# Deformable convolution and expert layer on eight cores: a new order of sampling, and expert sums split between VectorE and GpSimd

## The chip, the cores and the metric

One Trainium2 chip, 8 cores. Each core computes one image of the batch of 8 and needs nothing from the others. The metric is the device time in microseconds of the slowest core. Three runs of the kernel before took 64.34, 64.37 and 64.52 us; their median is 64.37 us.

## The reference

For each image x of 64 channels and 16x16 pixels:

```python
x = x + deform_conv(ln_c(x))              # 8 groups of channels, 3x3 taps
t = to_tokens(x)                          # 256 tokens of 64 channels
t = t + experts(ln_t(t))                  # 16 experts, the best 2 weighted
x = from_tokens(t)

# deform_conv
off  = conv3x3(x, w_off)                  # 2 offsets per tap and group
attn = softmax(conv3x3(x, w_attn), taps)  # 1 weight per tap and group
samp = bilinear(x, base + off)            # 4 neighbours, 0 outside
out  = einsum('bgnkhw,bgkhw,ognk->bohw', samp, attn, w_out) + b_out

# experts
dispatch = top-2 of softmax(x @ gate_w + gate_b), renormalized
hidden = silu(x @ w1[e]) * (x @ w2[e])    # 64 -> 128
out = sum over e of dispatch[e] * (hidden @ w3[e])
```

All data is float32.

## The kernel before, in words

The 256 tokens of a core lie in two tiles of 128 partitions. Five engines run lists of their own, written out by hand, and meet at semaphores; there is no planner. What an engine does next is the order of the calls in its list (SP from line 293, GpSimd from 309, VectorE from 388, ScalarE from 683, TensorE from 826).

**Front.** SP loads x_tok first (L295), then wxl, then the expert weights. ScalarE's queue loads wp, the positions and the constants cst (L685 to L687). VectorE takes the statistics (L398), GpSimd the power -0.5 (L331), VectorE the normalized x; TensorE transposes it (L838) after 20 warm-up matmuls (L831) that use no real data. TensorE then makes the position convolutions (`conv_pos`, `conv_xl`) and gathers overlapping windows of the image by selection (L879) into PSUM bank 3, which ScalarE copies to SBUF (`copy_windows`, L769).

**Sampling.** Bilinear sampling is a product: a weight of four rows times sixteen columns per sample, times a window of the image. The 9 taps of the two tiles make 18 units; two units are a group, so there are 9 groups. VectorE makes the row factors (`rows`, L431 to L451, in three chunks a, b, c; `row_weights`, L467, in pieces). GpSimd makes column distances (`col_distances`, L343, three parts per tile), of which ScalarE makes ramps (`abs_columns` L752, `hat_columns` L760). ScalarE also copies the second tile's centres px out of PSUM (`copy_centres`, L775). `build` (L275) multiplies row and column factors to the weights wgt: on GpSimd for the groups in `POOL_GROUPS` (2, 5, 7, 8), on VectorE for the rest. Per unit, TensorE transposes the weights (`transposes`, L897), ScalarE copies them out of PSUM (`evacuate`, L725, three buffers), and TensorE multiplies them with the windows (`window_products`, L914, 16 products of two passes). Of the five windows, ScalarE copies the first one's result (`first_window`, L717) and VectorE overwrites it by the others where a sample is beyond a row (`pick`, L522, four dependent instructions per group). Products of group n wait for the picks of group n - 2, as they reuse PSUM banks.

**Tail of the convolution.** Per tile, TensorE transposes the samples (`tail_transposes` L928, `tail_last` L938), ScalarE copies them (L730, L735), TensorE makes the output convolution (`tail_conv`, L948). VectorE adds the residual and normalizes (`residual_norm`, L532 to L546, GpSimd the power at L364); TensorE transposes y (`y_transpose`, L954), ScalarE copies it (`y_first`, L741).

**Experts.** The gate product (L960) is followed by the routing on VectorE (`route`, 13 short steps; GpSimd one power, L370). For each quad of four experts: TensorE makes h1 and h2 (`hidden`, L979), ScalarE the silu (L816), VectorE the multiply (`hidden`, L641), TensorE the output product (`expert_out`, L993), and VectorE adds it (`add_experts`, L655 and L660): four instructions of 64 columns in two interleaved chains, and after the fourth quad a sum of the two chains (L665), which SP stores. There are four quads per tile, eight steps. The list of VectorE's calls in the expert part stands at L667 to L681, TensorE's at L1016 to L1030.

## Time and profile before

| | |
|---|---|
| median of three runs | 64.37 us (64.34 to 64.52) |
| the profiled execution's own time | 64.19 us |
| its span, core 3 | 62.1 us (61.5 to 62.1 over the cores) |
| PE, matmul busy | 50.1 us (81%), 803 instructions |
| DVE (VectorE) busy | 45.7 us (74%), 173 instructions |
| ACT (ScalarE) busy | 30.1 us (49%), 67 instructions |
| POOL (GpSimd) busy | 17.6 us (28%), 30 instructions |
| mean granted TensorE clock | 0.972 to 0.999 over the cores |

The span runs from the core's first to its last instruction; the device time has 2.1 us more. Busy PE time is modelled and overlaps between matmuls. PEld is TensorE's weight load. The granted clock is a share of 2.4 GHz, so 0.50 is 1.2 GHz. Where a row ends in brackets, the engine was idle before it for so many microseconds, and the name behind the arrow is what released it.

### The profile page before, as it was taken

To read this page: it belongs to the slowest core of one execution; us is meant where nothing else is said; L and a number is where in the kernel's file an instruction comes from. 1 tells how busy PE (TensorE), PEld (TensorE's weight loads), DVE (VectorE), ACT (ScalarE), POOL (GpSimd) and SP (SyncE) were. 2 spreads that over 40 slices of the span, in tenths; PEclk is the share of its full clock that TensorE was granted. 3 is DMA by queue.
4 is the path that set the end of the run, shared out by engine and by line. 5 is a ranking of instruction groups with operands and counts; after the bars stand their busy time and mean duration, and the time that the engine had idled before them with its cause. 6 is when DMAs were issued, how large, how long until landed. Compare 5 with 4: busy or idle time off the path is not lost.

```text
span 62.1 us, 2057 instructions; the slowest of 8 cores (61.5 to 62.1 us)
## 1 busy us (share of the span) xinstructions
PE 50.1 (81%) x803; PEld 42.6 (68%) x803; DVE 45.7 (74%) x173; ACT 30.1 (49%) x67; POOL 17.6 (28%) x30
## 2 busy tenths in 40 slices
PE   3996999526997999996999699999965997959400
PEld 2664899304985887885898588896944986849300
DVE  4544789989959799569534474789977499998870
ACT  0520306793929999799975536138031333032000
POOL 5119105600699109409950012030011003000000
PEclk9999999997569999999999999999999999999999
DMA  0792399893000000000000000000000000000000
GB/s 0 171 154 89 63 253 222 173 309 116 1 5 0 11 0 0 0 0 16 0 0 0 0 11 0 0 0 0 11 0 0 0 0 11 5 21 0 0 0 21
DMA packets 1553, 2.58 MB, mean 42 GB/s; under 512 B 772, under 2 KB 1160, under 8 KB 1416
## 3 DMA queue, kind: packets, MB, share of 16 engines
q1 hardware_dynamic: 1248, 2.25, 15.6%
q10 hardware_dynamic: 296, 0.21, 1.3%
q8 instruction: 6, 0.10, 0.6%
q14 instruction: 3, 0.02, 0.1%
HBM read 2.39 MB, written 0.07 MB: 40 GB/s over the span
## 4 chain that ended last, share of the span: by engine, by line
PE 43%; DVE 28%; issue 11%; ACT 11%; POOL 4%; POOLq 0%; DVEq 0%; ACTq 0%
PE banks L914 16%; PE banks L897 13%; DVE acc L660 6%; PE banks L979 5%; DVE hid L641 5%; ACT wgt_t L725 4%; ACT silu L816 3%; DVE wgt L275 2%; DVE samp L522 2%; PE banks L858 1%; PE banks L948 1%; POOL rstd L331 1%; PE banks L993 1%; DVE hrow L443 1%; DVE beyond L431 1%
## 5 line engine op out<-in xcount | busy, mean ns | idle before, releaser
L522 DVE COPY_PREDICATED samp<-beyond,banks 128x128 f32<-128x128 uint32 x36 | 10.9, 302 | 6.2 <-ACT samp L717 5.3
L897 PE MATMUL banks<-ident,wgt 128*128 128x128 f32 x72 | 10.6, 289 | 3.4 <-ACT win L769 1.7
L914 PE MATMUL banks<-win,wgt_t 128*64 128x80 f32 x288 | 13.0, 248 | 0.0
L725 ACT ACTIVATE wgt_t<-banks 128x512 f32<-128x512 f32 x18 | 10.6, 592 | 5.1 <-PE banks L897 3.1
L914 PEld LDWEIGHTS banks<-win,wgt_t 128*64 128x64 f32 x288 | 11.5, 147 | 1.6 <-issue 1.0
L897 PEld LDWEIGHTS banks<-ident,wgt 128*128 128x128 f32 x72 | 8.0, 145 | 5.1 <-DVE wgt L275 2.1
L816 ACT ACTIVATE silu<-banks 128x512 f32<-128x512 f32 x8 | 4.8, 598 | 10.2 <-PE banks L979 10.2
L275 POOL TENSOR_TENSOR wgt<-wrow,hcol 128x1024 f32<-128x1024 f32 x4 | 7.7, 1929 | 5.3 <-ACT hcol L760 5.3
L979 PE MATMUL banks<-y_ch,w12s 64*128 64x128 f32 x128 | 9.0, 283 | 0.1
L979 PEld LDWEIGHTS banks<-y_ch,w12s 64*128 64x128 f32 x128 | 7.7, 187 | 0.6 <-issue 0.2
L993 PE MATMUL banks<-w3s,hid 128*64 128x64 f32 x128 | 5.5, 228 | 1.9 <-DVE hid L641 1.9
L343 POOL TENSOR_TENSOR hcol<-px,cst 128x384 f32<-128x384 f32 (+1 forms) x5 | 4.3, 882 | 7.9 <-ACT px L775 4.3
L993 PEld LDWEIGHTS banks<-w3s,hid 128*64 128x64 f32 x128 | 4.4, 137 | 3.0 <-DVE hid L641 2.6
L641 DVE TENSOR_TENSOR hid<-silu,banks 128x512 f32<-128x512 f32 x8 | 5.5, 683 | 1.2 <-ACT silu L816 1.2
L275 DVE TENSOR_TENSOR wgt<-banks,hcol 128x512 f32<-128x512 f32 (+1 forms) x7 | 6.2, 915 | 0.1
L660 DVE SCALAR_TENSOR_TENSOR acc<-banks,disp,acc 128x64 f32<-128x64 f32 x28 | 6.1, 276 | 0.0
L831 PE MATMUL banks<-warm 128*128 128x256 bf16 x25 | 4.8, 368 | 1.1 <-DVE warm L390 1.1
L831 PEld LDWEIGHTS banks<-warm 128*128 128x128 bf16 x25 | 3.2, 133 | 2.2 <-DVE warm L390 1.1
L752 ACT ACTIVATE hcol<-hcol 128x384 f32<-128x384 f32 (+2 forms) x6 | 3.1, 517 | 2.9 <-DVE hcol L504 2.9
L364 POOL TENSOR_TENSOR rstd<-var_eps,minus_half 128x1 f32<-128x1 f32 x2 | 1.1, 550 | 10.3 <-DVE var_eps L542 10.3
L717 ACT ACTIVATE samp<-banks 128x128 f32<-128x128 f32 x9 | 2.5, 278 | 1.6 <-PE banks L914 1.6
L370 POOL TENSOR_TENSOR gexp<-euler,gdif 128x1 f32<-128x1 f32 x2 | 1.1, 547 | 7.6 <-DVE gdif L565 7.6
(100 smaller groups left out, 57.7 us busy)
## 6 DMA issues: line engine op xcount, KB each, us to landing
w12s<-in_w SPq DMA_DIRECT2D x2, 512.0 KB, 6.3
w3s<-in_w SPq DMA_DIRECT2D x1, 512.0 KB, 9.0
wxl<-in_w_xl SPq DMA_DIRECT2D x1, 360.0 KB, 4.6
wp<-in_w_pos ACTq DMA_DIRECT2D x1, 180.0 KB, 3.0
wo<-in_w_out SPq DMA_DIRECT2D x1, 160.0 KB, 6.9
x_tok<-in_x SPq DMA_DIRECT2D x1, 64.0 KB, 2.8
out_tokens<-result SPq DMA_DIRECT2D x2, 32.0 KB, 1.5
cst<-in_small ACTq DMA_DIRECT2D x1, 20.0 KB, 4.2
```

Of the source, the lines that this page charges most:

```text
L275: return eng.tensor_tensor(wgt[n % WGT_BUFS][:, lo:hi], row_factors(units[0], units[-1] + 1).unsqueeze(3).broadcast_to(shape), hcol[:, s, ...
L343: nc.gpsimd.tensor_tensor(hcol[:, SAMPLES * j + lo:SAMPLES * j + hi, :], px[:, j, lo:hi].unsqueeze(2).broadcast_to(shape), col_no.unsqueez ...
L522: nc.vector.copy_predicated(samp[:, 2 * n:2 * n + 2].rearrange("p u g c -> p (u g) c"), past[:, 2 * G * n:2 * G * (n + 1), v - 1].unsqueez ...
L641: nc.vector.tensor_tensor(hid[q % 2][:], silu[q % 2][:], banks[:, H2_BANK + q % 2, :], ALU.mult).then_inc(s_hid, 1)
L660: nc.vector.scalar_tensor_tensor(acc[:, j, e % 2], src, disp[:, j, e:e + 1], x1[:, j] if e == 0 else acc[:, j, e % 2], ALU.mult, ALU.add). ...
L725: nc.scalar.activation(wgt_t[u % 3][:], banks[:, TR_BANK + u % 2, :] .rearrange("p (a t) -> p a t", a=PAIRS), ACT.Copy).then_inc(s_ev, 1)
L816: nc.scalar.activation(silu[q % 2][:], banks[:, H1_BANK + q % 2, :], ACT.Silu).then_inc(s_silu, 1)
L831: nc.tensor.matmul(banks[:, MM_BANK, 0:2 * P], warm[:, 0:P], warm[:, 0:2 * P], start=True, stop=True)
L897: last = nc.tensor.transpose(banks[:, TR_BANK + u % 2, P * a:P * (a + 1)], wgt[n % WGT_BUFS][:, g:g + 2].rearrange("p g r w -> p (g r w)") ...
L914: last = nc.tensor.matmul(slots[half, :, 0:CW], wgt_t[u % 3][:, a, half], win[:, a], start=True, stop=True)
L979: last = nc.tensor.matmul(banks[:, bank + q % 2, P * i:P * (i + 1)], w12[rows, e, :], y_ch[rows, j], start=True, stop=True)
L993: last = nc.tensor.matmul(banks[half, EO_BANK + q % 2, C * i:C * (i + 1)], hid[q % 2][:, tokens], w3s[:, QUAD * (q % QUADS) + i, :], start ...
```

## The change

- ScalarE's queue issues positions and cst ahead of wp.
- The windows are gathered in PSUM bank 5; ScalarE copies them ahead of the row factors, and TensorE waits for the copies at the first products, not at the second unit's transposes. The second tile's centres are copied ahead of the first evacuations.
- Four warm-up matmuls stand behind the convolutions, and four behind the first two units' transposes.
- Group 3's weights are built by GpSimd, not by VectorE. GpSimd makes the second part of the second tile's column distances ahead of group 2, the third behind group 3. VectorE builds group 6 ahead of picks 2 and 3, and group 4 ahead of pick 1.
- wgt_t has four buffers, not three.
- The chunk b's first step goes behind the softmax start; row-weight pieces are cut so that group 3's has a piece of its own.
- Pick 8 goes ahead of the first routing steps; the last tail copy of tile 0 goes ahead of one evacuation.
- For six of the eight quads VectorE makes one instruction of 128x256 that scales the four expert outputs by the gate, and GpSimd adds the results over quads, adds the residual x1, and sums four columns of experts into base. The last quad of each tile is added to base by four dependent instructions. The last quad of the second tile is made in two steps of two experts each.
- The second tile's normalization goes ahead of the first scaling, its transpose of y one step later.

Lines that only move are shown in their new order.

```diff
+EXPERT_STEPS = tuple((0, QUAD * q, QUAD) for q in range(QUADS)) + ((1, 0, 4), (1, 4, 4), (1, 8, 4), (1, 12, 2), (1, 14, 2))
+WHOLE = {0: (0, 1, 2), 1: (4, 5, 6)}
-WARM = (20, 5)
+WARM = (20, 5, 4, 4)
+EVAC_BUFS = 4
-WROW_PIECES = ((0, 2), (2, 4), (4, 6), (6, 9), (9, 10), (10, 12), (12, 14), (14, 18))
-POOL_GROUPS = (2, 5, 7, 8)
+WROW_PIECES = ((0, 2), (2, 4), (4, 6), (6, 8), (8, 9), (9, 10), (10, 12), (12, 14), (14, 18))
+POOL_GROUPS = (2, 3, 5, 7, 8)
-        POS_BANKS, XL_BANKS, IMG_BANK, WIN_BANK = (0, 6), (1, 7), 2, 3
+        POS_BANKS, XL_BANKS, IMG_BANK, WIN_BANK = (0, 6), (1, 7), 2, 5
...
             col_distances(1, 0)
+            col_distances(1, 1)
             build(2)
-            col_distances(1, 1)
+            build(3)
             col_distances(1, 2)
             build(5)
             first_shares()
             build(7)
             build(8)
+            def add_scaled(q):
+                j = EXPERT_STEPS[q][0]
+                pool.wait_ge(s_acc, expert_reads(q + 1))
+                if q == WHOLE[j][2]:
+                    pool.wait_ge(s_total, 3 * j + 2)
+                nc.gpsimd.tensor_tensor(total[:, j], total[:, j], scaled[q % 2][:], ALU.add).then_inc(s_total, 1)
+            def add_residual(j):
+                pool.wait_ge(s_total, 3 * j + 1)
+                pool.wait_ge(s_norm2[j], NORM2["x1"])
+                nc.gpsimd.tensor_tensor(total[:, j, 0], total[:, j, 0], x1[:, j], ALU.add).then_inc(s_total, 1)
+            def sum_total(j):
+                pool.wait_ge(s_total, 3 * j + 3)
+                nc.gpsimd.tensor_tensor(pair_sum[:, j], total[:, j, 0:2], total[:, j, 2:4], ALU.add).then_inc(s_sum, 1)
+                pool.wait_ge(s_sum, 2 * j + 1)
+                nc.gpsimd.tensor_tensor(base[:, j], pair_sum[:, j, 0], pair_sum[:, j, 1], ALU.add).then_inc(s_sum, 1)
             token_deviation(0)
             gate_exp(0)
             token_deviation(1)
+            add_scaled(1)
+            add_residual(0)
+            add_scaled(2)
+            sum_total(0)
             gate_exp(1)
+            add_scaled(5)
+            add_residual(1)
+            add_scaled(6)
+            sum_total(1)
...
-            rows("b", "beyond")
             first_columns()
             soft(0, "amax")
             soft(0, "ash")
-            for step in ("count", "trow", "drow"):
+            for step in ("beyond", "count", "trow", "drow"):
                 rows("b", step)
...
             pick(0)
-            build(3, group_units(3))
...
-            pick(1)
             build(4, (8,))
             build(4, (9,))
+            pick(1)
+            build(6, group_units(6))
             pick(2)
             pick(3)
-            build(6, group_units(6))
...
             pick(7)
+            pick(8)
             for step in route_steps[:ROUTE["gdif"]]:
                 route(0, step)
-            pick(8)
...
+            def scale_experts(q):
+                j, first, n = EXPERT_STEPS[q]
+                dve.wait_ge(s_eo, q + 1)
+                dve.wait_ge(s_route[j], ROUTE["disp"])
+                if q == 5:
+                    dve.wait_ge(s_total, 1)
+                if q == 6:
+                    dve.wait_ge(s_total, 3)
+                dst = total[:, j] if q == WHOLE[j][0] else scaled[q % 2][:]
+                nc.vector.tensor_tensor(
+                    dst, banks[:, EO_BANK + q % 2, 0:QUAD * C].rearrange("p (i c) -> p i c", c=C),
+                    disp[:, j, first:first + n].unsqueeze(2).broadcast_to([P, QUAD, C]), ALU.mult).then_inc(s_acc, 1)
+            def finish_experts(q):
+                j, first, n = EXPERT_STEPS[q]
+                dve.wait_ge(s_eo, q + 1)
+                for i in range(n):
+                    e = first + i
+                    k = e - (E - QUAD)
+                    if k == 0:
+                        dve.wait_ge(s_sum, 2 * j + 2)
+                        before = base[:, j]
                     else:
+                        dve.wait_ge(s_acc, expert_reads(q) + i)
+                        before = partial[:, j, k - 1]
+                    after = result[:, j] if k == QUAD - 1 else partial[:, j, k]
+                    nc.vector.scalar_tensor_tensor(after, banks[:, EO_BANK + q % 2, C * i:C * (i + 1)],
+                                                   disp[:, j, e:e + 1], before, ALU.mult, ALU.add).then_inc(s_acc, 1)
+            hidden(0)
+            for step in route_steps[ROUTE["gdif"]:]:
+                route(0, step)
+            hidden(1)
+            for step in ("x1", "stats", "moments", "eps"):
+                residual_norm(1, step)
+            scale_experts(0)
+            residual_norm(1, "y")
+            hidden(2)
+            scale_experts(1)
+            hidden(3)
+            scale_experts(2)
+            for step in route_steps[:ROUTE["hot1"]]:
+                route(1, step)
+            hidden(4)
+            finish_experts(3)
+            for step in route_steps[ROUTE["hot1"]:]:
+                route(1, step)
+            hidden(5)
+            scale_experts(4)
+            hidden(6)
+            scale_experts(5)
+            hidden(7)
+            scale_experts(6)
+            hidden(8)
+            finish_experts(7)
+            finish_experts(8)
...
-            act.dma_start(wp[:], w_pos).then_inc(s_wp, 16)
             act.dma_start(img_c[C:C + GRID, :], positions).then_inc(s_grid, 16)
             act.dma_start(cst[:], small).then_inc(s_cst, 16)
+            act.dma_start(wp[:], w_pos).then_inc(s_wp, 16)
...
             hat_columns(0, 0)
+            copy_windows()
             row_weights("b")
             abs_columns(0, 1)
             hat_columns(0, 1)
+            copy_centres()
             evacuate(0)
-            copy_windows()
             evacuate(1)
-            copy_centres()
             abs_columns(0, 2)
             hat_columns(0, 2)
+            abs_columns(1, 0)
             first_window(0)
             evacuate(2)
             evacuate(3)
+            hat_columns(1, 0)
...
                     evacuate(2 * n + 2)
+                    if n == 6:
+                        tail_last(0)
                     evacuate(2 * n + 3)
...
             conv_xl(1)
+            keep_warm(WARM[2])
...
-                if u == 1:
-                    pe.wait_ge(s_win, 2)
...
             def window_products(n):
+                if n == 0:
+                    pe.wait_ge(s_win, 2)
...
             transposes(0)
             transposes(1)
+            keep_warm(WARM[3])
...
-            for q in range(TILES * QUADS):
+            for q in range(len(EXPERT_STEPS)):
                 hidden(q)
                 if q == 1:
                     tail_transposes(1)
                     tail_last(1)
                 if q == 3:
-                    gate_logits(1)
+                    y_transpose(1)
                 if q >= 1:
                     expert_out(q - 1)
                 if q == 1:
                     tail_conv(1)
-                if q == 2:
-                    y_transpose(1)
+                if q == 3:
+                    gate_logits(1)
```

The multiplies, silus and products take their width from `EXPERT_STEPS`; `expert_reads` counts the VectorE instructions that have read expert outputs.

## Rows read from the trace of the kernel before

**Rows 1.** Chain of work that ended last: shares of the span by engine
```profile
PE 43%; DVE 28%; issue 11%; ACT 11%; POOL 4%; POOLq 0%; DVEq 0%; ACTq 0%
```

**Rows 2.** DMA issues: tile, queue, count, KB, us from issue to landing
```profile
wp<-in_w_pos ACTq DMA_DIRECT2D x1, 180.0 KB, 3.0
x_tok<-in_x SPq DMA_DIRECT2D x1, 64.0 KB, 2.8
```

**Rows 3.** Order of time, front: start us, us, engine, line, operation
```profile
0.74 0.41 ACTq L685 DMA_DIRECT2D wp<-in_w_pos  x1
...
3.53 0.35 DVE L398 BATCH_NORM_STATS2 stats<-x_tok 128x6 f32<-128x64 f32 x2 [0.93 <-DMA x_tok<-in_x]
...
5.63 0.49 PE L838 MATMUL banks<-ident,xn 128*128 128x128 f32 x2 [0.50 <-DVE xn L406]
...
6.69 0.60 PE L858 MATMUL banks<-wp,img_a 128*64 128x72 f32 x12
```

**Rows 4.** Order of time, TensorE, first groups
```profile
14.51 0.76 PE L897 MATMUL banks<-ident,wgt 128*128 128x128 f32 x4 [1.72 <-ACT win L769]
15.21 2.40 PE L914 MATMUL banks<-win,wgt_t 128*64 128x80 f32 x32
...
19.31 1.12 PE L897 MATMUL banks<-ident,wgt 128*128 128x128 f32 x8 [0.34 <-ACT wgt_t L725]
20.36 1.33 PE L914 MATMUL banks<-win,wgt_t 128*64 128x80 f32 x32
```

**Rows 5.** Busy time by stretch: PE, PEld, DVE, ACT, POOL, PEclk, DMA share, GB/s
```profile
15.00:15.50 0.50, 0.50 (x6) 0.29 (x6) 0.47 (x3) 0.19 (x1) 0.00 (x0) 0.50 0.06 8
```

**Rows 6.** Order of time, VectorE, ScalarE and GpSimd, towards group 2
```profile
10.83 0.39 DVE L443 TENSOR_TENSOR hrow<-banks,cst 128x224 f32<-128x224 f32 x1
...
12.61 0.63 ACT L760 ACTIVATE hcol<-hcol 128x512 f32<-128x512 f32 x1
...
15.81 0.23 ACT L775 ACTIVATE px<-banks 128x72 f32<-128x72 f32 x1
...
16.11 0.84 POOL L343 TENSOR_TENSOR hcol<-px,cst 128x384 f32<-128x384 f32 x1 [4.27 <-ACT px L775]
```

**Rows 7.** Order of time, TensorE, where later stages begin
```profile
29.35 1.09 PE L897 MATMUL banks<-ident,wgt 128*128 128x128 f32 x8 [0.56 <-DVE wgt L275]
...
35.06 0.80 PE L948 MATMUL banks<-wo,samp_t 128*64 128x64 f32 x20 [0.53 <-ACT samp_t L735]
...
40.06 2.06 PE L979 MATMUL banks<-y_ch,w12s 64*128 64x128 f32 x32
...
47.34 0.33 PE L954 MATMUL banks<-ident,y_tok 128*128 128x128 f32 x1 [1.28 <-DVE y_tok L546]
...
49.43 1.16 PE L979 MATMUL banks<-y_ch,w12s 64*128 64x128 f32 x16
```

**Rows 8.** Order of time, VectorE and GpSimd, picks, a build, and the end
```profile
22.05 1.31 DVE L522 COPY_PREDICATED samp<-beyond,banks 128x128 f32<-128x128 uint32 x4
...
23.24 1.93 POOL L275 TENSOR_TENSOR wgt<-wrow,hcol 128x1024 f32<-128x1024 f32 x1 [2.81 <-ACT hcol L760]
...
24.45 1.31 DVE L522 COPY_PREDICATED samp<-beyond,banks 128x128 f32<-128x128 uint32 x4
...
55.82 0.68 DVE L641 TENSOR_TENSOR hid<-silu,banks 128x512 f32<-128x512 f32 x1
56.42 0.85 DVE L660 SCALAR_TENSOR_TENSOR acc<-banks,disp,acc 128x64 f32<-128x64 f32 x4
...
60.01 0.23 DVE L665 TENSOR_TENSOR result<-acc 128x64 f32<-128x64 f32 x1
```

**Rows 9.** Groups of instructions by shape: count, busy us, mean ns
```profile
L660 DVE SCALAR_TENSOR_TENSOR acc<-banks,disp,acc 128x64 f32<-128x64 f32 x28 | 6.1, 276 | 0.0
...
L504 DVE TENSOR_TENSOR hcol<-banks,cst 128x256 f32<-128x256 f32 x1 | 0.4, 416 | 0.0
L357 POOL TENSOR_TENSOR samp<-samp,arec 128x128 f32<-128x128 f32 x1 | 0.4, 413 | 0.0
```

More of the change, by code:

```diff
@@ L148, in block_kernel @@
         wgt = [sb(f"wgt{i}", [P, 2 * G, ROWS, W]) for i in range(WGT_BUFS)]
-        wgt_t = [sb(f"wgt_t{i}", [P, PAIRS, P]) for i in range(3)]
+        wgt_t = [sb(f"wgt_t{i}", [P, PAIRS, P]) for i in range(EVAC_BUFS)]
         samp = sb("samp", [P, UNITS, G, CG])
@@ L177, in block_kernel @@
         hid = [sb(f"hid{i}", [HID, QUAD * P]) for i in range(2)]
[L178 removed]
+        scaled = [sb(f"scaled{i}", [P, QUAD, C]) for i in range(2)]
+        total = sb("total", [P, TILES, QUAD, C])
+        pair_sum = sb("pair_sum", [P, TILES, 2, C])
+        base = sb("base", [P, TILES, C])
+        partial = sb("partial", [P, TILES, QUAD - 1, C])
         result = sb("result", [P, TILES, C])
         banks = ctx.enter_context(nc.psum_tensor("banks", [P, 8, 512], F32))
[L183 removed]
+        POS_BANKS, XL_BANKS, IMG_BANK, WIN_BANK = (0, 6), (1, 7), 2, 5
         TROW_COLS = slice(SAMPLES, 2 * SAMPLES)
@@ L288, in wait_build, with expert_reads @@
                 eng.wait_ge(s_tr, 2 * (n - WGT_BUFS + 1))
+        def expert_reads(steps):
+            return sum(1 if q in WHOLE[j] else n for q, (j, _, n) in enumerate(EXPERT_STEPS[:steps]))
         def group_units(n):
@@ L681, in _ @@
-            add_experts(TILES * QUADS - 1)
+                width = P * EXPERT_STEPS[q][2]
+                nc.vector.tensor_tensor(hid[q % 2][:, 0:width], silu[q % 2][:, 0:width],
+                                        banks[:, H2_BANK + q % 2, 0:width], ALU.mult).then_inc(s_hid, 1)
+            def scale_experts(q):
+                j, first, n = EXPERT_STEPS[q]
+                dve.wait_ge(s_eo, q + 1)
+                dve.wait_ge(s_route[j], ROUTE["disp"])
[7 more added lines that the diff above has]
+                    disp[:, j, first:first + n].unsqueeze(2).broadcast_to([P, QUAD, C]), ALU.mult).then_inc(s_acc, 1)
@@ L815, in gate_hidden @@
                     act.wait_ge(s_hid, q - 1)
-                nc.scalar.activation(silu[q % 2][:], banks[:, H1_BANK + q % 2, :], ACT.Silu).then_inc(s_silu, 1)
-            for q in range(TILES * QUADS):
+                width = P * EXPERT_STEPS[q][2]
+                nc.scalar.activation(silu[q % 2][:, 0:width], banks[:, H1_BANK + q % 2, 0:width],
+                                     ACT.Silu).then_inc(s_silu, 1)
+            for q in range(len(EXPERT_STEPS)):
                 gate_hidden(q)
@@ L913, in window_products @@
                         for half in HALVES:
-                            last = nc.tensor.matmul(slots[half, :, 0:CW], wgt_t[u % 3][:, a, half], win[:, a],
+                            last = nc.tensor.matmul(slots[half, :, 0:CW], wgt_t[u % EVAC_BUFS][:, a, half], win[:, a],
                                                     start=True, stop=True)
@@ L963, in hidden @@
             def hidden(q):
-                j = q // QUADS
+                j, first, n = EXPERT_STEPS[q]
                 if q == 0:
@@ L975, in hidden @@
                     pe.wait_ge(s_hid, q - 1)
-                for i in range(QUAD):
-                    e = QUAD * (q % QUADS) + i
+                for i in range(n):
                     for rows, bank in ((slice(0, C), H1_BANK), (slice(C, P), H2_BANK)):
-                        last = nc.tensor.matmul(banks[:, bank + q % 2, P * i:P * (i + 1)], w12[rows, e, :],
+                        last = nc.tensor.matmul(banks[:, bank + q % 2, P * i:P * (i + 1)], w12[rows, first + i, :],
                                                 y_ch[rows, j], start=True, stop=True)
@@ L983, in expert_out @@
             def expert_out(q):
+                j, first, n = EXPERT_STEPS[q]
                 pe.wait_ge(s_hid, q + 1)
@@ L988, in expert_out @@
                 if q >= 2:
-                    pe.wait_ge(s_acc, QUAD * (q - 1))
-                for i in range(QUAD):
+                    pe.wait_ge(s_acc, expert_reads(q - 1))
+                for i in range(n):
                     for half in HALVES:
@@ L1016, in _ @@
             gate_logits(0)
-            for q in range(TILES * QUADS):
+            for q in range(len(EXPERT_STEPS)):
                 hidden(q)
```

69 lines of the change are left out of this document (17 added, 52 removed).

## The prediction

> **What bounds the kernel now.** I read the chain of work that ended last first, then TensorE in order of time, then the engines that it waits for. Along the chain TensorE has 43%, VectorE 28%, and no other engine above 11% [rows 1]: the group stage hangs on TensorE, the expert stage on both in turn. So I follow TensorE's starts through five stages and ask at each what holds it.
>
> In the front the first statistics wait 0.93 us for x_tok, and TensorE idles 0.50 us ahead of its first transposes [rows 3]; the 180 KB of wp are issued beside x_tok and land in about the same time, 3.0 against 2.8 us [rows 2].
>
> Ahead of the groups TensorE waits 1.72 us for the windows before its second unit of transposes [rows 4]. Behind those waits its granted clock falls to 0.50, which is 1.2 GHz [rows 5], and the first 32 window products take 2.40 us where the next 32 take 1.33 at 2.4 GHz [rows 4]. Group 2's transposes start at 19.31, group 6's at 29.35 after a wait of 0.56 for VectorE's build, the expert products at 40.06, the second tile's at 49.43 after a wait of 1.28 for y_tok, and the last result is written at 60.24 [rows 4, 7, 8].
>
> **The change, stage by stage.** *Front.* wp moves behind positions and cst on ScalarE's queue, so x_tok loses its rival. The gain lies between 0 and 0.50, since TensorE's idle time is only 0.50 and the statistics could come 0.93 earlier [rows 3]. I take 0.45: two loads landing together says that they shared the engines. What it delays is wp itself: wanted at 6.69 now, issued at 0.74 [rows 3] and landed 3.0 later [rows 2]. Two issues of this kind go ahead of it, about 1 us, so it lands near 4.7; with 0.50 taken off the demand the margin is over a microsecond. **-0.45.**
>
> *Up to group 2's transposes.* The windows' copies go ahead of the row factors in ScalarE, into another bank, so the second unit's transposes no longer wait; the 1.72 goes. Eight warm-up matmuls go into the holes; they cost nothing, as TensorE waits there anyway. If the clock stays up, the products cost 1.33, not 2.40. What is late next is GpSimd's group 2. Its chain: the row distances end at 10.83 + 0.39 = 11.22, the second column ramp 12.61 + 0.63 = 13.24, thus 2.02 later [rows 6]. Moving "beyond" of the second chunk behind the softmax start makes the row distances about 0.1 later (an instruction of that width, near the row's 0.39, now stands between, while those it was in front of come earlier): ramp at 13.34. The copy of the centres, 0.23, now follows at once instead of at 15.81: 13.5. GpSimd then makes two column distances, not one, ahead of the build: 2 x 0.84, and 1.93 for the build [rows 6, 8] give 17.1, and with the weight load 17.2, against 19.31 [rows 4]. TensorE's own path (first evacuation near 13.9, two units of products, 1.33, four units' transposes) is there sooner. **-2.1.** If the clock falls as before, 1.07 more for the products.
>
> *Groups 2 to 6.* Transposes and products of one group take 20.36 - 19.31 + 1.33, less a few hundredths of overlap: some 2.3 [rows 4]. Four groups are 9.15, against 29.35 - 19.31 = 10.04 [rows 4, 7]. For that nothing may be late: group 3's build leaves VectorE for GpSimd, where a group costs 1.93 [rows 8], and group 6's moves ahead of two picks. GpSimd ends group 3 at 17.1 + 1.9 = 19.0, and it is wanted at 17.2 + 2.3 = 19.5: half a microsecond of cover. By the same counting VectorE's picks keep 0.3 or so ahead of the products that reuse their banks. Fourth evacuation buffer: no price. **-0.9**, bounds 0 and -1.1.
>
> *Groups 6 to the experts.* The evacuation of the last tail block moves ahead of one more group evacuation, which takes away the 0.53 that the output convolution waited [rows 7]; but pick 6 is still in front of the residual on VectorE, so the transpose of y now waits near 0.4. Pick 8 goes ahead of the routing; the routing comes later, under the first expert quad. **-0.2**, bounds 0 and -0.5.
>
> *Experts, first tile.* The normalization of the second tile goes ahead of the scaling, and TensorE's transpose of y one quad later, so the 1.28 goes [rows 7]. New waits: the gate product behind ScalarE's copy of y, 0.2, and some 0.3 from the denser order. **-0.8**, bounds -0.3 and -1.2.
>
> *Experts, second tile.* Each quad's four adds, 0.85 together [rows 8], become one scaling of 128x256 from PSUM; the row of that shape from PSUM is 0.42 [rows 9]. But the fourth quads now have four adds in one dependent chain, each 0.276 [rows 9] and a hop, 4 x 0.30 = 1.2. Up to the multiply of the seventh quad, at 55.82 [rows 8], VectorE saves 0.43 for one quad and 0.23 for the final sum, pays 0.35 for a chain, and has its fifth multiply ready when the silu is, as half the routing now runs in an earlier wait (some half a microsecond, an estimate): 0.8 less. Behind it stands GpSimd: add of 256 (between 0.41 at 128 [rows 9] and 0.84 at 384 [rows 6]; midway, 0.63), sum of 128 at 0.41, sum of 64 near 0.3 (an estimate on the same line; bounds 0 and 0.41), then four adds. Product 0.6 (an estimate, near half the 1.16 of a quad's hidden products at 49.43 [rows 7]), scaling 0.42, GpSimd 1.35 with hops 0.1, adds 1.2: 3.7, and 0.5 for the half quad's hidden products in front. Before, 60.24 - 56.50 = 3.74 [rows 8]. So 0.5 is given back. **-0.3**, bounds +0.3 and -0.8. The reshaped sums themselves earn little; the order does.
>
> GpSimd works here where VectorE did. By the rows one build costs 1.93 there, and the add of 256 is 0.63 by interpolation. The Trainium skill (GPSIMD Engine Reference, section 3.1) measures tensor_tensor at 1.96 times VectorE's time; by that the add would be 0.82, an estimate, and the sum 0.2 higher. The trace does not bear that ratio out: 0.63 against the 0.42 of VectorE's same shape is 1.5. The sum goes by the rows.
>
> Sum: 0.45 + 2.1 + 0.9 + 0.2 + 0.8 + 0.3 = 4.75. The profiled execution took 64.19 (span 62.1, 2.1 around it); 64.19 - 4.75 = 59.44. The median of the runs is 0.18 higher: **59.6**.
>
> **Rivals.** *x_tok is not sooner.* The loads share engines later instead, or the fixed time of a load rules; then 59.6 + 0.45 = 60.05. Against it: the two loads that land together [rows 2].
>
> *The clock falls all the same.* Before it fell TensorE had done convolutions, idled, and done four transposes [rows 4, 5]; between the new warm-up matmuls and the first products it still has short holes and transposes. The products then cost 1.07 more, of which GpSimd's chain hides a little: 0.9, so 60.5.
>
> *The end waits for GpSimd.* If its adds cost what 384 columns do (0.84, and 0.41 for each small one), the end and one place before come 0.3 to 0.5 later: 60.0.
>
> *Slower: GpSimd stops VectorE.* Groups 2, 3 and 5 on GpSimd, 3 x 1.93 = 5.8 nearly in one row, lie beside the densest stretch of picks and builds. If VectorE stood still during them, with 0.3 to 0.5 of cover, 5.4 would be lost: 59.6 + 5.4 = 65.0. It decides from a stall of 4.8, five sixths of those builds. Against it: four picks beside a GpSimd build (23.24 to 25.17) took 1.31, and four with GpSimd idle 1.31 [rows 8]. The Trainium skill (GPSIMD Engine Reference, section 1) says that the engines share SBUF interfaces, with contention for two SBUF inputs or a two-port mode; the picks, builds and scalings here mostly have one operand in PSUM.
>
> *The change does not do what it says:* an order that leaves a wait as long as the ones removed, back within 0.3% (about what a measurement of this kernel can tell from no change): 64.4.
>
> **How the numbers follow.** Forecast 0.60; x_tok not sooner 0.15; clock 0.12; end on GpSimd 0.08; GpSimd stops VectorE 0.03; nothing 0.02. Faster has the first four, 0.95; same 0.02; slower 0.03. The range goes from the stage bounds taken partly together (0.7 more gain: 58.9) to the clock rival with one of the other two rivals' 0.45 and a little of the stage bounds: 61.2.
>
> **What would show it.** In the changed profile: first transposes 0.4 to 0.5 sooner; granted clock near 1.00 from 14 to 18; group 2's transposes near 16.7; no TensorE hole over 0.3 up to group 6; the expert products near 36.3; at the end GpSimd's three adds between the last scaling and four adds of 0.28 on VectorE. Wrong if the clock row shows 0.50 again, if picks exceed 0.33 beside GpSimd's builds, or if TensorE waits for group 3.

## The result and the profile after

The changed kernel takes 60.50 us (median of four runs, 60.34 to 60.76), the kernel before 64.36 us beside it (64.10 to 64.52). The ratio is 0.941 [0.936, 0.945], a gain of 3.9 us. The profiled execution took 60.47 us; its slowest core is core 6. The forecast was 59.6 us, a gain of 4.75. Four of the six stages came as worked out or a little better; the first and the last did not, and they more than make up the difference.

The page after: its head, the busy times of the engines, and the chain that ended last by engine (compare [rows 1]).

```profile
span 58.7 us, 2075 instructions; the slowest of 8 cores (58.1 to 58.7 us)
...
PE 49.8 (85%) x811; PEld 42.4 (72%) x811; DVE 42.7 (73%) x154; ACT 29.9 (51%) x68; POOL 24.6 (42%) x41
...
PE 35%; DVE 30%; DMA 9%; ACT 8%; issue 7%; POOL 4%; ACTq 2%; POOLq 1%; DVEq 0%
```

TensorE is busy for 49.8 us where it was for 50.1, in 3.4 us less span. GpSimd has seven us more. A DMA with 9% of the chain is new. The DMA issues of after (compare [rows 2]) and TensorE in order of time (compare [rows 3, 4, 7]) say which:

```profile
wp<-in_w_pos ACTq DMA_DIRECT2D x1, 180.0 KB, 5.4
x_tok<-in_x SPq DMA_DIRECT2D x1, 64.0 KB, 2.1
```

```profile
5.30 0.63 PE L906 MATMUL banks<-ident,xn 128*128 128x128 f32 x2
...
7.13 0.60 PE L926 MATMUL banks<-wp,img_a 128*64 128x72 f32 x12 [0.54 <-DMA wp<-in_w_pos]
...
14.66 1.33 PE L983 MATMUL banks<-win,wgt_t 128*64 128x80 f32 x32 [0.31 <-ACT wgt_t L789]
...
17.69 1.09 PE L964 MATMUL banks<-ident,wgt 128*128 128x128 f32 x8 [0.68 <-ACT wgt_t L789]
...
45.30 0.37 PE L1047 MATMUL banks<-y_ch,w12s 64*128 64x128 f32 x1
```

The first convolution waits for wp, which nothing waited for before, although x_tok lands in 2.1 us where it took 2.8. The first 32 products take 1.33 us where they took 2.40, as the granted clock is now full in the stretch that held 0.50 [rows 5]. Busy time by stretch, columns as in [rows 5] (the first row is taken up at the end):

```profile
3.75:4.75 1.00, 1.00 (x7) 0.70 (x5) 0.28 (x2) 0.00 (x0) 1.00 (x3) 1.00 0.00 0
...
15.00:18.00 3.00, 2.32 (x40) 1.99 (x36) 2.86 (x10) 2.91 (x9) 3.00 (x3) 1.00 0.09 27
```

The starts of the stages, before (core 3, [rows 3, 4, 7, 8]) and after (core 6), and what each stage changed by, the change of its start taken off that of its end:

| up to the start of | before | after | stage | forecast |
|---|---|---|---|---|
| first convolution | 6.69 | 7.13 | +0.44 | -0.45 |
| group 2's transposes | 19.31 | 17.69 | -2.06 | -2.1 |
| group 6's transposes | 29.35 | 26.81 | -0.92 | -0.9 |
| expert products | 40.06 | 37.04 | -0.48 | -0.2 |
| second tile's products | 49.43 | 45.30 | -1.11 | -0.8 |
| end of the last result | 60.24 | 56.79 | +0.68 | -0.3 |

The table sets the slowest core of one profile against the slowest of the other. Over all eight cores the first convolution starts at 6.30 to 7.18 us before (median 6.68) and at 6.50 to 7.13 after (median 6.88), so by the medians the front lost 0.2, not 0.44. From there to the end of the last result every core of the changed kernel takes 49.65 to 49.71 us: the front decides which core is the slowest. In the kernel before that stretch is 53.55 to 53.63 us on four cores and 52.91 to 52.96 on the other four (0, 1, 6, 7), whose granted clock stayed at 1.00 up to group 2. TensorE of core 1 before the change:

```profile
15.53 1.53 PE L914 MATMUL banks<-win,wgt_t 128*64 128x80 f32 x32
...
19.20 1.09 PE L897 MATMUL banks<-ident,wgt 128*128 128x128 f32 x8 [1.12 <-POOL wgt L275]
```

There the first 32 products took 1.53 us, and group 2's transposes already waited for GpSimd's build.

VectorE of after in order of time, the front, four picks, the second tile's routing and the end (compare [rows 3, 8]):

```profile
2.86 0.35 DVE L442 BATCH_NORM_STATS2 stats<-x_tok 128x6 f32<-128x64 f32 x2 [0.26 <-DMA x_tok<-in_x]
...
17.77 1.30 DVE L566 COPY_PREDICATED samp<-beyond,banks 128x128 f32<-128x128 uint32 x4
...
45.94 0.17 DVE L600 TENSOR_TENSOR logit<-banks,gb 128x16 f32<-128x16 f32 x1
...
46.35 0.49 DVE L609 TENSOR_TENSOR gdif<-top 128x1 f32<-128x1 f32 x1
...
47.03 0.36 DVE L612 CAST top_nof<-top_no 128x2 f32<-128x2 uint32 x1
47.42 0.39 DVE L616 TENSOR_TENSOR hot<-cst,top_nof 128x16 f32<-128x16 f32 x2
47.74 0.68 DVE L685 TENSOR_TENSOR hid<-silu,banks 128x512 f32<-128x512 f32 x1
...
51.28 0.68 DVE L685 TENSOR_TENSOR hid<-silu,banks 128x512 f32<-128x512 f32 x1
...
55.48 0.28 DVE L716 SCALAR_TENSOR_TENSOR partial<-banks,disp,base 128x64 f32<-128x64 f32 x1 [0.92 <-POOL base L417]
...
56.51 0.28 DVE L716 SCALAR_TENSOR_TENSOR result<-banks,disp,partial 128x64 f32<-128x64 f32 x1
```

And GpSimd's builds of groups 2 and 3, its work beside that routing, and its last three adds:

```profile
15.70 3.82 POOL L285 TENSOR_TENSOR wgt<-wrow,hcol 128x1024 f32<-128x1024 f32 x2
...
46.10 0.72 POOL L404 TENSOR_TENSOR total<-total,scaled 128x256 f32<-128x256 f32 x1 [0.18 <-DVE scaled L698]
46.91 0.46 POOL L415 TENSOR_TENSOR pair_sum<-total 128x128 f32<-128x128 f32 x1
47.45 0.34 POOL L417 TENSOR_TENSOR base<-pair_sum 128x64 f32<-128x64 f32 x1
...
53.72 0.72 POOL L404 TENSOR_TENSOR total<-total,scaled 128x256 f32<-128x256 f32 x1 [0.21 <-DVE scaled L698]
54.52 0.46 POOL L415 TENSOR_TENSOR pair_sum<-total 128x128 f32<-128x128 f32 x1
55.05 0.32 POOL L417 TENSOR_TENSOR base<-pair_sum 128x64 f32<-128x64 f32 x1
```

Two things are to be seen. At the end VectorE waits 0.92 us for GpSimd's base, then runs the last quad's adds in one chain: from the end of the seventh multiply (51.96) to the end of the result it is 4.83 us, and 3.74 before. And beside GpSimd's adds three short routing steps are stretched: gdif takes 0.49 us, 0.16 in the first tile, where GpSimd stands idle; the cast 0.36 against 0.17; the pair of hot 0.39 against 0.26. Each of the three ends 0.02 us after the GpSimd add beside it: 46.84 and 46.82, 47.39 and 47.37, 47.81 and 47.79.

### The profile page after: what moved, and what is told of

It reads as the page before. It is cut to its first block, busy times and chain, and to the rows that moved or that the text cites. A ratio compares the mean times of both kernels' runs of the same rounds, so it can differ in the third digit from the quotient of the medians.

```text
span 58.7 us, 2075 instructions; the slowest of 8 cores (58.1 to 58.7 us)
## 1 busy us (share of the span) xinstructions
PE 49.8 (85%) x811; PEld 42.4 (72%) x811; DVE 42.7 (73%) x154; ACT 29.9 (51%) x68; POOL 24.6 (42%) x41
## 4 chain that ended last, share of the span: by engine, by line
PE 35%; DVE 30%; DMA 9%; ACT 8%; issue 7%; POOL 4%; ACTq 2%; POOLq 1%; DVEq 0%
PE banks L983 17%; PE banks L964 11%; DMA wp<-in_w_pos 9%; DVE hid L685 5%; DVE samp L566 4%; DVE partial L716 3%; ACT wgt_t L789 3%; PE banks L1062 2%; POOL rstd L378 2%; PE banks L926 1%; DVE scaled L698 1%; POOL total L404 1%; DVE gdif L609 1%; PE banks L1047 1%; DVE hrow L487 1%
## 5 line engine op out<-in xcount | busy, mean ns | idle before, releaser
L983 PE MATMUL banks<-win,wgt_t 128*64 128x80 f32 x288 | 11.9, 236 | 0.3 <-ACT wgt_t L789 0.3
L983 PEld LDWEIGHTS banks<-win,wgt_t 128*64 128x64 f32 x288 | 10.5, 137 | 1.8 <-issue 1.2
L883 ACT ACTIVATE silu<-banks 128x512 f32<-128x512 f32 (+1 forms) x9 | 5.0, 550 | 10.8 <-PE banks L1047 9.7
L285 POOL TENSOR_TENSOR wgt<-wrow,hcol 128x1024 f32<-128x1024 f32 x5 | 9.6, 1933 | 1.3 <-ACT hcol L824 1.1
L899 PE MATMUL banks<-warm 128*128 128x256 bf16 x33 | 6.5, 368 | 1.1 <-DVE warm L434 1.1
L685 DVE TENSOR_TENSOR hid<-silu,banks 128x512 f32<-128x512 f32 (+1 forms) x9 | 5.6, 622 | 1.4 <-ACT silu L883 1.4
L899 PEld LDWEIGHTS banks<-warm 128*128 128x128 bf16 x33 | 4.2, 133 | 2.6 <-DVE warm L434 1.1
L404 POOL TENSOR_TENSOR total<-total,scaled 128x256 f32<-128x256 f32 x4 | 2.9, 726 | 5.9 <-DVE scaled L698 5.9
L285 DVE TENSOR_TENSOR wgt<-banks,hcol 128x512 f32<-128x512 f32 (+1 forms) x6 | 5.0, 863 | 0.1
L816 ACT ACTIVATE hcol<-hcol 128x384 f32<-128x384 f32 (+2 forms) x6 | 3.1, 518 | 3.2 <-DVE hcol L548 3.2
L824 ACT ACTIVATE hcol<-hcol 128x384 f32<-128x384 f32 (+2 forms) x6 | 3.1, 522 | 0.1
```

The costliest lines, as they stand in the source:

```text
L285: return eng.tensor_tensor(wgt[n % WGT_BUFS][:, lo:hi], row_factors(units[0], units[-1] + 1).unsqueeze(3).broadcast_to(shape), hcol[:, s, ...
L404: nc.gpsimd.tensor_tensor(total[:, j], total[:, j], scaled[q % 2][:], ALU.add).then_inc(s_total, 1)
L685: nc.vector.tensor_tensor(hid[q % 2][:, 0:width], silu[q % 2][:, 0:width], banks[:, H2_BANK + q % 2, 0:width], ALU.mult).then_inc(s_hid, 1)
L883: nc.scalar.activation(silu[q % 2][:, 0:width], banks[:, H1_BANK + q % 2, 0:width], ACT.Silu).then_inc(s_silu, 1)
L899: nc.tensor.matmul(banks[:, MM_BANK, 0:2 * P], warm[:, 0:P], warm[:, 0:2 * P], start=True, stop=True)
L983: last = nc.tensor.matmul(slots[half, :, 0:CW], wgt_t[u % EVAC_BUFS][:, a, half], win[:, a], start=True, stop=True)
```

## The experiments

Times are medians; each ratio is against the kernel before on the same chip. Two kernels differ where their intervals part. Two figures against the changed kernel are against its two medians, 60.28 and 60.50.

**The changed kernel again.** No edit; it is the base for the next three.

> The changed kernel as it is, a yardstick for the other three on the same chip. Expected 60.5 us, within 0.3.

60.28 us (60.09 to 60.56), ratio 0.939 [0.935, 0.943]. The first convolution starts between 6.08 and 6.89 over the cores, and four cores wait for wp.

**wp first again.**

```diff
+            act.dma_start(wp[:], w_pos).then_inc(s_wp, 16)
             act.dma_start(img_c[C:C + GRID, :], positions).then_inc(s_grid, 16)
             act.dma_start(cst[:], small).then_inc(s_cst, 16)
-            act.dma_start(wp[:], w_pos).then_inc(s_wp, 16)
```

> wp is issued first again on ScalarE's queue, all else as in the changed kernel. Theory (moving wp behind the small loads makes it land last and holds the first convolution): the first convolution starts at 6.3 to 6.9 on the cores and never behind wp, and the time falls by 0.1 to 0.4, to 60.1 to 60.4. Rival (the sooner x_tok is worth more than the later wp): the time rises by 0.2 to 0.5, to 60.7 to 61.0.

60.35 us (60.22 to 60.61), ratio 0.940 [0.936, 0.944]: no change. On the slowest core wp now lands 2.6 us after its issue and x_tok takes 2.4; no core waits for wp. Yet the slowest core begins its convolutions at 6.93, against 6.89. My theory, that the late wp costs 0.1 to 0.4, fell, and what the rival expected did not come either.

**wp on SP's queue, between x_tok and wxl.**

```diff
             sp.dma_start(x_tok[:], x_tokens).then_inc(s_x, 16)
+            sp.dma_start(wp[:], w_pos).then_inc(s_wp, 16)
...
-            act.dma_start(wp[:], w_pos).then_inc(s_wp, 16)
```

> wp is issued on SP's queue between x_tok and wxl, ScalarE issues only positions and cst. Theory: x_tok stays sooner by 0.5 to 0.7, wp lands before 6.0, the first convolution starts near 6.5, and the time falls by 0.3 to 0.5 to 60.0 to 60.2. Rival (wxl becomes the late load, or the front is held by the warm-up's clock): the second convolution waits for wxl instead, 60.5 as before.

60.31 us (59.88 to 60.59), ratio 0.938 [0.934, 0.943]: no change either, with x_tok at 1.9 and wp waited for nowhere. TensorE of this kernel's slowest core shows what is left:

```profile
5.30 0.64 PE L906 MATMUL banks<-ident,xn 128*128 128x128 f32 x2
5.72 1.27 PE L899 MATMUL banks<-warm 128*128 128x256 bf16 x5
6.93 0.60 PE L926 MATMUL banks<-wp,img_a 128*64 128x72 f32 x12
```

There is no wait in it. The 20 warm-up matmuls at the start end at about 5.3, and the transposes stand behind them; the next five take 1.27 us here, 0.71 on five other cores. So on the slowest cores the warm-ups themselves hold the front. The ratio, 1.8, is that of the window products at the two clock levels (2.40 and 1.33), but the profile's granted clock reads 1.00 in this stretch on all cores; why the same matmuls take 1.27 or 0.71 is not settled by it.

**No warm-ups behind the convolutions.** The eight matmuls left out use no real data.

```diff
-WARM = (20, 5, 4, 4)
+WARM = (20, 5, 0, 0)
```

> The eight warm-up matmuls behind the convolutions and behind the first transposes are taken out (they compute nothing that is used). Theory (they keep the clock): the granted clock falls to 0.50 near 14 to 18, the first 32 window products take 2.3 to 2.4 instead of 1.33, and the time rises by 0.7 to 1.2 to 61.2 to 61.7. Rival (the earlier windows alone keep the clock): clock 1.00 throughout and 60.5.

61.43 us (61.29 to 61.52), ratio 0.956 [0.951, 0.960]: 1.15 slower than the changed kernel beside it. The slowest core's stretch and its first products:

```profile
15.00:18.00 3.00, 3.00 (x28) 2.65 (x25) 2.83 (x11) 1.90 (x5) 3.00 (x3) 0.50 0.03 8
```

```profile
14.34 1.98 PE L983 MATMUL banks<-win,wgt_t 128*64 128x80 f32 x32 [0.74 <-ACT wgt_t L789]
16.25 2.56 PE L964 MATMUL banks<-ident,wgt 128*128 128x128 f32 x12
```

TensorE had waited 0.74 us for an evacuation, then begun the products; from 15 to 18 us it was granted 1.2 GHz. The products take 1.98 where they took 1.33, and the transposes behind them 0.21 us each where they took 0.14. In this execution three of the eight cores fell (mean clock 0.963 to 0.967, spans 59.5 to 59.7 us); the other five kept spans of 58.0 to 58.6. One such core sets the time.

**The old sums in the new order.** VectorE adds every quad by four instructions in two chains, GpSimd adds nothing; the order of the stage and the two pairs stay.

```diff
-            scale_experts(0)
+            add_experts(0)
...
-            finish_experts(7)
-            finish_experts(8)
+            add_experts(7)
+            add_experts(8)
```

> All as in the changed kernel, but each quad is added by VectorE as before (four instructions per quad in two chains, result as the sum of both) and GpSimd adds nothing; the last quad stays in two pairs. Theory (the reshaped sums lose at the end what they save before): up to the seventh multiply 0.4 later, behind it 0.9 sooner, so 0.3 to 0.6 less, 59.9 to 60.2. Rival (the reshaped sums are where the gain of the expert stage comes from): 61.0 or more.

59.51 us (59.47 to 59.66), ratio 0.926 [0.921, 0.930]: 0.8 to 1.0 faster than the changed kernel, more than I had expected. VectorE in order of time:

```profile
46.26 0.17 DVE L566 TENSOR_TENSOR logit<-banks,gb 128x16 f32<-128x16 f32 x1
...
46.67 0.16 DVE L575 TENSOR_TENSOR gdif<-top 128x1 f32<-128x1 f32 x1
...
47.02 0.17 DVE L578 CAST top_nof<-top_no 128x2 f32<-128x2 uint32 x1
47.22 0.26 DVE L582 TENSOR_TENSOR hot<-cst,top_nof 128x16 f32<-128x16 f32 x2
47.40 0.68 DVE L651 TENSOR_TENSOR hid<-silu,banks 128x512 f32<-128x512 f32 x1
...
51.27 0.68 DVE L651 TENSOR_TENSOR hid<-silu,banks 128x512 f32<-128x512 f32 x1
...
55.28 0.23 DVE L675 TENSOR_TENSOR result<-acc 128x64 f32<-128x64 f32 x1
```

The routing steps are short again, 1.14 us from logit to the fifth multiply, against 1.80. The seventh multiply starts at 51.27, the changed kernel's at 51.28; counted from the start of the second tile's products (45.09 here, 45.30 there) it is 6.18 us against 5.98. So of what one scaling saves over four adds, the stretched routing leaves 0.2. From the end of that multiply to the end it is 3.56 us, against 4.83. Up to the second tile's products both kernels take 38.17 us from their first convolution on, so the whole difference lies in the second tile.

**The last quad's adds start at x1, base comes last.**

```diff
-                        dve.wait_ge(s_sum, 2 * j + 2)
-                        before = base[:, j]
+                        dve.wait_ge(s_norm2[j], NORM2["x1"])
+                        before = x1[:, j]
...
+                if first + n == E:
+                    dve.wait_ge(s_acc, expert_reads(q) + n)
+                    dve.wait_ge(s_sum, 2 * j + 2)
+                    nc.vector.tensor_tensor(result[:, j], partial[:, j, QUAD - 1], base[:, j], ALU.add).then_inc(s_result, 1)
```

> The four adds of the last quad start from x1 and not from base; GpSimd no longer adds x1, and VectorE adds base in one more instruction of 64 columns at the end. So the adds no longer wait for GpSimd's sums. Theory (the end waits for GpSimd's chain): VectorE's wait of 0.92 for base goes, the end is 0.6 to 0.8 sooner, 59.7 to 59.9. Rival (the products of the last pair set the end, GpSimd only happens to be late): one add more, 60.6 to 60.8.

59.87 us (59.75 to 60.06), ratio 0.931 [0.927, 0.936]: 0.4 to 0.6 faster than the changed kernel, as expected. VectorE's end:

```profile
54.57 0.28 DVE L709 SCALAR_TENSOR_TENSOR partial<-banks,disp,x 128x64 f32<-128x64 f32 x1
54.88 0.99 DVE L709 SCALAR_TENSOR_TENSOR partial<-banks,disp,partial 128x64 f32<-128x64 f32 x3
55.91 0.23 DVE L714 TENSOR_TENSOR result<-partial,base 128x64 f32<-128x64 f32 x1
```

The wait for GpSimd is gone: its sums run beside the chain. The chain of dependent adds is still there, some 0.33 each, where e4's two chains need 0.24.

**Group 3 built by VectorE.**

```diff
-POOL_GROUPS = (2, 3, 5, 7, 8)
+POOL_GROUPS = (2, 5, 7, 8)
...
-            build(3)
...
+            build(3, group_units(3))
```

> Group 3's weights are built by VectorE again, behind pick 0; all else as in the changed kernel. Theory (VectorE had 0.3 of cover in groups 2 to 6): its 1.2 us push picks 1 and 2 behind the products that wait for them, TensorE idles 0.7 to 1.0 there, 61.1 to 61.5. Rival (VectorE has room, the order of the builds made the gain): 60.5.

61.22 us (61.11 to 61.28), ratio 0.952 [0.946, 0.958]: 0.7 to 0.9 slower, as expected. TensorE waits where it did not:

```profile
17.40 1.09 PE L964 MATMUL banks<-ident,wgt 128*128 128x128 f32 x8 [0.67 <-POOL wgt L285]
...
19.98 1.09 PE L964 MATMUL banks<-ident,wgt 128*128 128x128 f32 x8 [0.22 <-DVE wgt L285]
...
23.80 1.33 PE L983 MATMUL banks<-win,wgt_t 128*64 128x80 f32 x32 [0.45 <-DVE samp L565]
```

The build makes group 3 late by 0.22, and pushes the picks, which cost another 0.45. The first row says that group 2 hangs on GpSimd's build, as the prediction had it. In the changed kernel the row at 17.69 names ScalarE's copy; but GpSimd's build ends at 15.70 + 1.91 = 17.61, just ahead of it.

**The last quad in one step.**

```diff
-... + ((1, 0, 4), (1, 4, 4), (1, 8, 4), (1, 12, 2), (1, 14, 2))
+... + ((1, 0, 4), (1, 4, 4), (1, 8, 4), (1, 12, 4))
```

> The last quad of the second tile is one step of four experts, not two of two. Theory (the halves overlap products, silu and multiply): the end is 0.6 to 0.9 later, 61.1 to 61.4. Rival (two more half steps cost what they save): within 0.2 of 60.5.

61.14 us (61.07 to 61.30), ratio 0.950 [0.944, 0.956]: 0.6 to 0.9 slower, as expected. VectorE's wait for base, 0.92 in the changed kernel, becomes:

```profile
56.37 0.28 DVE L716 SCALAR_TENSOR_TENSOR partial<-banks,disp,base 128x64 f32<-128x64 f32 x1 [1.83 <-POOL base L417]
```

**The sampling half alone.** Sums, pairs and the order of the expert stage as before the change.

```diff
-            scale_experts(0)
-            residual_norm(1, "y")
+                if q == 1:
+                    add_experts(0)
+                    for step in ("x1", "stats", "moments", "eps", "y"):
+                        residual_norm(1, step)
...
                 if q == 3:
-                    y_transpose(1)
+                    gate_logits(1)
...
-                if q == 3:
-                    gate_logits(1)
+                if q == 2:
+                    y_transpose(1)
```

> The sampling half of the change alone: the whole expert stage (sums, eight whole steps, order of normalization, routing and transpose of y) is that of the kernel before. From the profiles the stage from the first expert products to the last result took 20.2 us before and 19.75 in the changed kernel. Theory (nearly all of the gain is the sampling half's): 0.3 to 0.6 above the changed kernel, 60.6 to 60.9. Rival (the expert half carries a third of the gain): 61.6 or more.

61.32 us (61.07 to 61.38), ratio 0.953 [0.949, 0.957], between what theory and rival expected. Of the changed kernel's 3.9 us the sampling half so gives 2.9, the expert half 0.8 to 1.0. TensorE waits for y_tok as before the change [rows 7]:

```profile
44.43 0.33 PE L969 MATMUL banks<-ident,y_tok 128*128 128x128 f32 x1 [1.36 <-DVE y_tok L556]
```

Between this kernel and the old sums in the new order, 61.32 and 59.51, lie only the earlier normalization, the later transpose of y and the pairs: they earn 1.8, and the reshaped sums take 0.8 to 1.0 of it back.

**The old sums, with GpSimd's five adds for nothing.** To the kernel with the old sums, five GpSimd adds of the first tile's shapes are given back on a spare tile that nothing reads, at the same places.

```diff
...
+            pool.wait_ge(s_acc, expert_reads(3))
+            pool.wait_ge(s_spare, 3)
+            nc.gpsimd.tensor_tensor(spare[:, 0], spare[:, 0], spare[:, 1], ALU.add).then_inc(s_spare, 1)
+            pool.wait_ge(s_spare, 4)
+            nc.gpsimd.tensor_tensor(spare[:, 1, 0:2], spare[:, 0, 0:2], spare[:, 0, 2:4], ALU.add).then_inc(s_spare, 1)
...
```

> The kernel with old sums on VectorE (measured at 59.51), and beside it GpSimd makes five adds of the changed kernel's shapes on a spare tile that nothing else reads, at the changed kernel's places in the first tile. Theory (GpSimd's adds slow those VectorE instructions beside them that have two operands in SBUF or none in PSUM): the routing steps behind logit take 0.3 to 0.5 where they take 0.16 to 0.26 without the adds, the fifth multiply starts 0.3 to 0.6 later, 59.7 to 60.1. Rival (the stretched steps of the changed kernel were something else): the same durations as without the adds, 59.5.

59.95 us (59.69 to 60.18), ratio 0.934 [0.931, 0.937]: 0.4 slower than without them, though no result hangs on them; in the profile the second tile, from its products to the last result, takes 11.08 us where it took 10.42. VectorE, then GpSimd, in order of time:

```profile
46.08 0.17 DVE L581 TENSOR_TENSOR logit<-banks,gb 128x16 f32<-128x16 f32 x1
...
46.50 0.50 DVE L590 TENSOR_TENSOR gdif<-top 128x1 f32<-128x1 f32 x1
...
47.19 0.35 DVE L593 CAST top_nof<-top_no 128x2 f32<-128x2 uint32 x1
47.58 0.39 DVE L597 TENSOR_TENSOR hot<-cst,top_nof 128x16 f32<-128x16 f32 x2
47.89 0.68 DVE L666 TENSOR_TENSOR hid<-silu,banks 128x512 f32<-128x512 f32 x1
```

```profile
46.24 0.73 POOL L406 TENSOR_TENSOR spare<-spare 128x256 f32<-128x256 f32 x1 [0.23 <-DVE acc L685]
...
47.59 0.34 POOL L410 TENSOR_TENSOR spare<-spare 128x64 f32<-128x64 f32 x1
```

The routing is stretched as in the changed kernel, 1.81 us from logit to multiply where it took 1.14. gdif again ends with the add beside it (47.00 and 46.97), and so does hot (47.97 and 47.93). So it is GpSimd's work beside them that stretches these steps, not what they compute or wait for.

**A multiply ahead of the routing.** On the old sums: the sixth expert multiply goes ahead of the first tile's final sum and of the rest of the routing.

```diff
+            hidden(5)
+            sum_experts(0)
             for step in route_steps[ROUTE["hot1"]:]:
                 route(1, step)
-            hidden(5)
             add_experts(4)
```

> Old sums on VectorE, and the sixth multiply goes ahead of the first tile's final sum and of the second half of the routing. Theory (TensorE's hole of 0.73 ahead of that product is made by VectorE's order): the hole shrinks to under 0.2, the end 0.2 to 0.4 sooner, 59.1 to 59.3. Rival (the scaled adds of that quad, which wait for the routing, set the rest): 59.5.

59.52 us (59.45 to 59.58), ratio 0.927 [0.924, 0.929]: no change. TensorE's hole of 0.73 ahead of that step's output products goes, and comes back one step later:

```profile
51.98 0.69 PE L1024 MATMUL banks<-w3s,hid 128*64 128x64 f32 x16 [0.83 <-DVE hid L651]
```

The rival was right here: the routing and the adds behind it set the pace on VectorE, in whichever order.

**Old sums, with the front's two edits.** The kernel just above, with wp behind x_tok on SP's queue and two warm-ups in place of five.

```diff
-WARM = (20, 5, 4, 4)
+WARM = (20, 2, 4, 4)
...
             sp.dma_start(x_tok[:], x_tokens).then_inc(s_x, 16)
+            sp.dma_start(wp[:], w_pos).then_inc(s_wp, 16)
...
-            act.dma_start(wp[:], w_pos).then_inc(s_wp, 16)
```

> As the kernel with the multiply first, with wp on SP's queue behind x_tok and two instead of five warm-up matmuls behind the first transposes. Theory (on the slowest cores those warm-ups run at 1.2 GHz and hold the first convolution): the first convolution starts at 6.4 or sooner on all cores and the time falls by 0.2 to 0.4 against it. Rival (the convolution then runs at 1.2 GHz itself, or the clock falls later): no change or slower.

59.11 us (59.09 to 59.28), ratio 0.920 [0.918, 0.923], 0.4 faster than the kernel above and 1.2 to 1.4 faster than the changed kernel: the best version found. Its latest core begins its convolutions at 6.49, a little behind the 6.4 that I expected, the kernel above at 6.93. The rival came in a small form: on two cores the first twelve matmuls of the convolution take 0.75 and 0.83 us where they took 0.60. The place of wp alone earned nothing on the changed kernel; whether the fewer warm-ups earn the 0.4 alone, or only with it, was not tried apart.

## Why the prediction was right or wrong

**Up to group 2: right in mechanism, and in size for the core that it was read from.** The wait for the windows went, the clock stayed up, and GpSimd's group 2 is what comes late next, with ScalarE's copy less than 0.1 from it: -2.06 against -2.1. That the warm-ups keep the clock is shown by leaving them out (+1.15). But on the four cores of the kernel before whose clock never fell this stage took 12.02 to 12.05 us, against 12.62 on core 3, and it takes 10.54 to 10.61 in the changed kernel. Against those four it gives 1.5, by GpSimd's earlier build; no run moves the copy of the centres alone. Core 1, one of the four, wrote its last result at 60.11, core 3 at 60.24. So the clock by itself could have taken no more than 0.13 off the slowest core of that execution.

**Groups 2 to 6: right.** -0.92 against -0.9, with no wait of TensorE in the rows. VectorE could not have kept the build of group 3 (+0.7 to 0.9).

**x_tok sooner: the load yes, the gain no.** x_tok took 1.8 to 2.1 us over the cores, 2.2 to 2.8 before, and the statistics came 0.67 earlier on the slowest core. The step that failed is "I take 0.45": I read the price from the 0.50 us that TensorE idled on core 3 [rows 3], and from that core alone. On others the 20 warm-ups at the start end only at about 5.3 us (core 0 of the kernel before began its transposes at 5.30 without a wait), and nothing behind them can begin earlier, however early x is. In the changed kernel all eight cores begin them at 5.22 to 5.30. The second failure is "it lands near 4.7": I moved a landing time of 3.0 us along with the issue, as if it belonged to the load. Issued about one us later, wp took 5.4 us. But the wp that came late cost nothing measurable, as the time was the same with wp first again and with wp in time behind the sooner x_tok; the warm-ups held the slowest core at 6.93 in both. So the 0.45 of the rival "x_tok is not sooner" was lost, though x_tok was sooner.

**Groups 6 to the experts, and the first tile: right in direction,** and each 0.3 more than forecast, -0.48 and -1.11. In the first of them the transpose of y waited 0.66, not the 0.4 that I allowed. What made up for it is in no term: the expert products now start 1.27 us after the last window products, 1.73 before. So that size is luck. Without the order of the expert stage the wait for y_tok stands (1.36 us in the sampling half alone).

**Second tile: wrong, +0.68 against -0.3,** and outside the term's own bounds. The forecast had 0.8 less up to the seventh multiply and 0.5 more behind it. Measured from the start of the second tile's products, that multiply comes 0.41 sooner (6.39 us before, 5.98 after), and behind it there is 1.09 more (3.74 and 4.83). Behind it two sizes were off. GpSimd's add of 256 columns was put midway between two rows, 0.63; it took 0.72 to 0.73, nearer the row of 384. That is 1.7 times VectorE's 0.42; the 1.5 in the prediction came from the interpolated 0.63, not from a row. With 0.46 and 0.32 for the small sums and a hop before each, the first of the last adds starts at 55.48, 1.84 us behind the end of the last scaling (53.64); the prediction had 1.45. The four adds took 1.31, not 1.2. Starting the chain at x1 took 0.4 to 0.6 of that away. Ahead of the multiply, VectorE's routing was stretched by 0.66 beside GpSimd's adds, which I had not priced at all. The spare adds show this cost by itself, 0.67 from logit to multiply and 0.44 in the time. Nor did "the reshaped sums themselves earn little" hold: they cost 0.8 to 1.0, and the order and the pairs earn 1.8.

**The total: nearer than its terms.** The stages add up to -3.45 us, 1.3 short of the forecast's 4.75: the front and the second tile miss by 0.89 and 0.98, and 0.6 more than forecast in two middle stages is set against them. The two profiled executions differ by 3.72, more than the stages, as 2.1 us lay outside the span before and 1.8 after; no term is about that, and no run explains it. So part of the nearness of 60.5 to 59.6 is luck.

**The signs.** The clock, the time of the picks and the order of the adds at the end came as written. The first transposes came 0.33 sooner, not 0.4 to 0.5; group 2's at 17.69, not near 16.7; and TensorE has holes of 0.54 (for wp) and 0.68 (ahead of group 2), where none over 0.3 was to be.

**The rivals.** "The end waits for GpSimd" happened, and so did the cost of "x_tok is not sooner". "GpSimd stops VectorE" did not happen where I put it: the four picks at 17.77 took 1.30 us beside a GpSimd build, as [rows 8] had it. It happened in a small form in the routing, whose operands lie in SBUF. The Trainium skill (GPSIMD Engine Reference, section 1) names for this contention VectorE instructions with two SBUF inputs, or in a two-port mode. The runs agree: gdif and hot, with two inputs in SBUF, were stretched from 0.16 to 0.49 and from 0.26 to 0.39, and picks, with one operand in PSUM, were not. The cast has one input and was stretched too; in which mode it runs no row here shows. I had that sentence in hand and asked it only about picks, builds and scalings, not about the routing.

## What to carry to other kernels

A serial sum given to a slower engine just ahead of the end is paid in full, however much busy time it frees; start the last chain from something that is ready, and add the slow engine's share last. When work moves to another engine, look at what runs beside it, not only at who waits for it: a short instruction can be held until the one beside it ends. An earlier load earns only what the next gate in line lets through, and the gate differs between cores, so it is read on all of them, and a gain that is read from the slowest core alone is limited by the next slowest.

## What the runs showed of the hardware

- GpSimd adds of 128x256 and less stretch small VectorE instructions on SBUF: one element per partition from 0.16 to 0.49 us, a cast of two from 0.17 to 0.36, two compares of 16 from 0.26 to 0.39. Each ended 0.02 to 0.04 us after the add beside it. Picks that read PSUM stayed at 1.30 for four.
- The same 180 KB of wp took 2.6 to 3.0 us over the cores from issue to landing when issued first on ScalarE's queue, 4.3 to 5.4 when issued one us later, and 2.6 to 4.4 behind x_tok on SP's. From 3.75 to 4.75 us the changed kernel's slowest core moved nothing (DMA share 0.00), with wp not landed; why is open.
- Without the warm-ups three of eight cores that run the same program fell to 1.2 GHz at the same place, and five did not. In the kernel before, four fell and four did not.
